# Cross-attention and quantised FFN on one core: token statistics, rounding of the tokens and the output additions of the first FFN are placed differently

## The chip, the cores and the metric

One core of one Trainium2 chip runs the whole program. The metric is device microseconds from start to end of one execution; lower is better. Engines are called PE (TensorE), DVE (VectorE), ACT (ScalarE), POOL (GpSimd) and SP (SyncE, which here only issues DMAs).

## The reference

Eight batches of 112 tokens x 256 features attend to 375 context rows with 16 heads of 16. Two layers follow each other; every step adds to the tokens through a tanh gate.

```python
x = x + tanh(g_xattn[0]) * L0_xattn(_layernorm(x), ctx, mask0, ...)     # LN of x and ctx again, softmax over 375
x = x + tanh(g_ffn[0])   * L0_ffn(_layernorm(x), clip_x, clip_down, w_gate, w_up, w_down)
x = x + tanh(g_xattn[1]) * L1_xattn(_layernorm(x), ctx, mask1, maskqk, ...)
x = x + tanh(g_ffn[1])   * L1_ffn(_layernorm(x), w_gate, w_up, w_down)
# L0_ffn: one scale for the whole tensor
def _act_fake_quant(x, clip_factor):
    scale = sigmoid(clip_factor) * max(abs(x)) / 127
    return clip(round(x / scale), -128, 127) * scale
h = _act_fake_quant(silu(gate) * up, clip_down[0])
return einsum('bsi,hi->bsh', h, _weight_fake_quant(w_down))
# L1_ffn: fp4 blocks of 16 along the last dimension, for tokens, hidden values and weights
```

The maximum over all tokens in the first FFN is a barrier: nothing of the FFN can be rounded before the last batch has left the attention. The second FFN quantises by blocks and works batch by batch.

## The kernel before, in words

Each engine has its own program; semaphores join them. The program has four stages: attention 0, first FFN, attention 1, second FFN. An attention is a software pipeline over the eight batches (`NB`). The order of work within a turn is written out by hand in `ORDER`, and in `DRAIN` for the turn after the last one, where only the last batch (number 7) is left: `T` is a group of transposed scores on PE followed by the exponential on ACT (12 of them for a batch), `PV` the weighted values on PE, `NV` and `nkh`/`nkm` the values and key parts of the next layer's first batch, `WT` the transposes of the first FFN's weights (PE, copied by DVE), `TV` the layer norm statistics of batches 0 to 6 on DVE (`token_moments`: seven `bn_stats`, seven `bn_aggr`), `TS` their inverse roots on ACT (`token_deviations`: Ln, then Exp), `E`, `D`, `G`, `OUT` the way from the attention sums over heads (`normalise_heads`) to the projection and to the addition to the tokens (`residual`). Every engine walks the same list and takes the items that concern it, in that order.

In `DRAIN` of the kernel before, DVE does `TV` behind `PV7`; after `D` it refines the inverse roots (`token_norms`), and in layer 0 normalises tokens 0 to 6 into `z` (L950) and takes their maximum (L956), in layer 1 clears `f_hq` (L1130) and quantises the tokens of batch 0 for the second FFN. Only then does it reach `OUT`, the residual of batch 7 (L1063).

Then, in the first FFN, batch 7 gets its statistics, its normalisation and maximum; the maximum is transposed and spread over the partitions by PE (`global_max`). DVE scales and clips all 2048 columns of `z` (L1154), adds the rounding constant (L1155) and subtracts it into `zq` (L1156). PE transposes `zq` (L1563), forms the output scale by matrices of ones (L1568), ACT and DVE copy one half of the features each to `zT` (L767, L1165), and PE does gate and up products in 12 steps (L1580), six blocks of features by two halves of the tokens. Down products (L1598) come per batch; for each, DVE multiplies the sums by the scale (L1193) and adds the result to the tokens (L1194, `y_done`). PE waits for `y_done` before it reuses a PSUM bank, after four batches. Between, DVE makes batch 0's statistics and its normalised tokens `xn` (L1200), and PE and ACT make its queries (`QX`, `Q`), which POOL splits into three bf16 parts (`split`, L524 and L529) and SP sends through DRAM to their rows.

Last, statistics of batches 1 to 7 on DVE, and attention 1 begins. There SP's queue holds in this order: queries of batch 0, constant rows (after `y_done` of all), context of batch 3, queries and keys of batch 1.

## Time and profile before

| | us |
|---|---|
| three runs | 600.47, 600.57, 604.8 |
| median | 600.57 |
| the profiled execution, own time | 605.35 |
| its span in the trace | 603.6 |
| PE / DVE / ACT / POOL busy | 487.9 / 386.1 / 251.3 / 133.6 |
| mean granted TensorE clock | 0.898 |

The profiled execution lasts 605.35 us, of which 1.75 us lie outside the span of its records. Times of the trace are microseconds from the span's start. The granted clock is the share of 2.4 GHz at which TensorE ran; 0.50 is 1.2 GHz. The drain of attention 0 runs from about 236 to 256, the first FFN from there to about 307, attention 1 to about 507, the second FFN to the end.

### The profile page before, as it was taken

The numbers are of one execution on the slowest core, as the hardware profiler recorded it, in microseconds if no ns is written. First come the engines' busy times: TensorE is split into PE (matmuls) and PEld (weight loads), VectorE is DVE, ScalarE is ACT, GpSimd is POOL, SyncE is SP. The second block draws the span as 40 slices with busy tenths as digits, with TensorE's granted clock in tenths as the row PEclk, the third lists the DMA queues.
The fourth block names the chain that finished last, engine by engine and source line by source line (L and its number), as shares of the span: only waits on it lengthen the run. The fifth ranks groups of instructions, "written<-read, shape, count | busy, mean of one in ns | idle before, by whom it ended". The sixth has DMA issues, their size and how long they took to land.

```text
span 603.6 us, 10735 instructions
## 1 busy us (share of the span) xinstructions
PE 487.9 (81%) x4003; PEld 329.3 (55%) x4003; DVE 386.1 (64%) x1196; ACT 251.3 (42%) x552; POOL 133.6 (22%) x147
## 2 busy tenths in 40 slices
PE   5658369999999888656657799999999985798984
PEld 2435246766666565434534567667667563465662
DVE  4357547988886753869956356556555546688972
ACT  3323126854865534336413335445445343122220
POOL 2212011365375434100022202202202000112120
PEclk8787569999999969859877799999999998989997
DMA  4877847546625630400036365474264100000000
GB/s 111 186 170 282 208 92 155 138 105 137 145 60 118 146 87 14 110 1 1 0 91 135 73 144 123 99 158 111 66 126 109 33 2 1 0 8 17 8 16 16
DMA packets 42343, 54.37 MB, mean 90 GB/s; under 512 B 19068, under 2 KB 35260, under 8 KB 40718
## 3 DMA queue, kind: packets, MB, share of 16 engines
q1 hardware_dynamic: 42018, 53.15, 38.1%
q8 instruction: 32, 0.52, 0.4%
q10 hardware_dynamic: 272, 0.52, 0.3%
q14 instruction: 21, 0.17, 0.1%
HBM read 40.53 MB, written 12.95 MB: 89 GB/s over the span
## 4 chain that ended last, share of the span: by engine, by line
PE 34%; issue 20%; DVE 16%; ACT 3%; POOL 1%; DMA 0%; POOLq 0%; SPq 0%; ACTq 0%; DVEq 0%
PE psum L1381 5%; PE psum L1626 4%; PE psum L1448 3%; PE psum L1435 3%; PE psum L1643 3%; PE psum L1417 3%; DVE arena L1010 2%; PE psum L1364 2%; PE psum L1481 2%; PE psum L1398 2%; PE psum L1314 1%; DVE arena L984 1%; DVE arena L1006 1%; PE psum L1634 1%; PE psum L1431 1%
## 5 line engine op out<-in xcount | busy, mean ns | idle before, releaser
L739 ACT ACTIVATE arena<-psum 125x448 f32<-125x448 f32 x192 | 94.0, 543 | 51.3 <-PE psum L1435 50.2
L1417 PE MATMUL psum<-arena 99*112 99x375 bf16 (+1 forms) x256 | 88.0, 359 | 32.1 <-issue 21.4
L1010 DVE CUSTOM_DVE_ANT_0 arena<-psum,maskqk 112x375 bf16<-112x375 f32 x128 | 68.4, 546 | 45.0 <-issue 43.7
L1006 DVE TENSOR_REDUCE arena<-psum 112x1 f32<-112x375 f32 x128 | 66.1, 543 | 34.2 <-PE psum L1417 31.7
L524 POOL TENSOR_TENSOR arena<-arena 128x750 f32<-128x750 f32 (+1 forms) x32 | 33.9, 1060 | 239.9 <-ACT arena L707 239.9
L1435 PEld LDWEIGHTS psum<-arena 102*125 102x125 bf16 x768 | 67.9, 142 | 14.0 <-ACT arena L739 3.7
L1435 PE MATMUL psum<-arena 102*125 102x112 bf16 x768 | 71.9, 226 | 1.9 <-ACT arena L739 1.9
L1417 PEld LDWEIGHTS psum<-arena 99*112 99x112 bf16 (+1 forms) x256 | 34.0, 136 | 60.4 <-issue 36.6
L1448 PE MATMUL psum<-arena 125*32 125x112 f32 x1536 | 58.8, 273 | 0.0
L1381 PE MATMUL psum<-arena,w_k 128*128 128x375 f32 x128 | 54.4, 553 | 1.4 <-DVE arena L973 1.4
L1398 PE MATMUL psum<-w_v,arena 128*125 128x256 f32 x192 | 53.4, 404 | 1.2 <-ACT arena L698 1.2
L698 ACT ACTIVATE arena<-psum 125x256 f32<-125x256 f32 x48 | 18.3, 382 | 74.1 <-PE psum L1398 74.0
L973 DVE SCALAR_TENSOR_TENSOR arena<-psum,b_k,arena 128x375 f32<-128x375 f32 x32 | 19.5, 608 | 40.3 <-PE psum L1381 37.7
L1398 PEld LDWEIGHTS psum<-w_v,arena 128*125 128x125 f32 x192 | 37.5, 204 | 13.0 <-issue 4.9
L1448 PEld LDWEIGHTS psum<-arena 125*32 125x32 f32 x1536 | 34.9, 112 | 16.2 <-issue 12.6
L1626 PE MATMUL psum<-wT,arena 128*112 128x352 f32 x128 | 41.3, 478 | 2.8 <-ACT arena L797 1.8
L529 POOL TENSOR_TENSOR arena<-arena 128x750 bf16<-128x750 f32 (+1 forms) x32 | 34.0, 1061 | 30.1 <-ACT arena L711 30.1
L1314 PE MATMUL psum<-identb 128*128 128x512 bf16 x117 | 35.7, 406 | 3.3 <-POOL identb L518 3.3
L1431 PE MATMUL psum<-identb,maskqk 112*125 112x448 bf16 x96 | 35.4, 369 | 1.1 <-DMA arena<-arena 0.6
L1381 PEld LDWEIGHTS psum<-arena,w_k 128*128 128x128 f32 x128 | 26.3, 221 | 14.7 <-issue 4.7
L711 ACT ACTIVATE arena<-arena 128x750 bf16<-128x750 f32 (+1 forms) x32 | 19.6, 611 | 34.6 <-POOL arena L524 34.5
L1626 PEld LDWEIGHTS psum<-wT,arena 128*112 128x112 f32 x128 | 23.4, 185 | 18.1 <-ACT arena L797 3.3
(193 smaller groups left out, 744.3 us busy)
## 6 DMA issues: line engine op xcount, KB each, us to landing
k_scr<-arena SPq DMA_DIRECT2D x48, 187.5 KB, 2.7
arena<-k_scr SPq DMA_DIRECT2D x16, 562.5 KB, 6.3
arena<-k_scr SPq DMA_DIRECT2D x16, 375.0 KB, 7.8
arena<-in_ctx_n SPq DMA_DIRECT2D x8, 375.0 KB
arena<-k_scr SPq DMA_DIRECT2D x16, 187.5 KB, 8.7
...
```

The source lines that it names most:

```text
L529: pool.tensor_tensor(parts[:, 2], rest, parts[:, 1], ALU.subtract).then_inc(s[low], 1)
L739: act.activation(pr[k % NP], t_bank[k % 2][0:KP, 0:GROUP * SQ], ACT.Exp).then_inc(s["p_ready"], 1)
L1006: dve.tensor_reduce(nmax[:, k:k + 1], s_bank[at_bank][0:SQ, 0:SK], AX.X, ALU.max, negate=True).then_inc(s["nmax_ready"], 1)
L1010: dve.tensor_tensor_reduce(masked[at_bank], s_bank[at_bank][0:SQ, 0:SK], maskqk[:, :], 1.0, -2 * INF, ALU.add, ALU.max, accum_out=nmax[:, ...
L1314: pe.matmul(bank, identb[:, 0, :], identb[:, :, :], start=True, stop=True)
L1381: last = pe.matmul(bank[:, 0:SK], w_k[l][:, kk, k * 128:k * 128 + 128], ctxT[:, kk, :], start=kk == 0, stop=kk == HALF - 1)
L1398: last = pe.matmul(bank[0:KP, 0:D], ctxT[:, kk, k * KP:(k + 1) * KP], w_v[l][:, kk, :], start=kk == 0, stop=kk == HALF - 1)
L1417: pe.matmul(s_bank[at % NS][0:SQ, 0:SK], qx[i][0:rows, k, :], kx[i][0:rows, k, :], start=True, stop=True).then_inc(s["s_mm"], 1)
L1431: pe.matmul(t_bank[k % 2][0:KP, 0:GROUP * SQ], maskqk[:, c * KP:(c + 1) * KP], identb[0:SQ, :, 0:SQ], start=True, stop=False, skip_group_c ...
L1435: last = pe.matmul(t_bank[k % 2][0:KP, j * SQ:(j + 1) * SQ], kx[i][0:ROWS_T, h, c * KP:(c + 1) * KP], qx[i][0:ROWS_T, h, :], start=not l, ...
L1448: last = pe.matmul(pv_bank[32 * j:32 * j + 32, g * SQ:(g + 1) * SQ], vx[i][:, c, GROUP * g + j, :], pr[k % NP][:, j * SQ:(j + 1) * SQ], st ...
L1626: last = pe.matmul(banks[2 * w + c][0:SQ, 0:NF // 2], f_zT[:, kk, :], wT1[w][:, kk * FP + c * (NF // 2):kk * FP + (c + 1) * (NF // 2)], st ...
```

## The change

`DRAIN` gets two items of its own for what hung on `D`: `ZN` (inverse roots of tokens 0 to 6 refined, then in layer 0 the normalised tokens, in layer 1 the clearing of `f_hq` and the quantisation of batch 0) and `ZM` (the maximum, layer 0). `TV` moves to the second place of the list, `TS` behind `T2`, `ZN` behind `NV2` in layer 0 and behind `T7` in layer 1, `ZM` behind `PV7`. The rounding of the tokens runs in two halves of the batches; ACT subtracts the constant for the first half, and PE, ACT and DVE handle the transposed tokens by halves of the batches too (ACT both copies of the first half, DVE both of the second). In the down stage DVE only multiplies, into four tiles in turn, and POOL adds to the tokens (`token_outputs`); in POOL's order these eight additions stand between the splits of batch 0's keys and queries for attention 1. The statistics of batch 0 wait for POOL's first addition, those of 1 to 7 for its eighth. Some semaphores are merged.

```diff
@@ -68,9 +68,9 @@
 SECOND = "XR X0 X1 QX Q K0"
 LAST_TURN = "S15 D W1 W2 A G OUT NK0 NK1"
 DRAIN = (
-    "T0 T1 NV0 T2 T3 PV0 PV1 nkh NV1 T4 T5 PV2 PV3 NV2 WT0 T6 T7 PV4 PV5 nkm WT1 T8 T9 WT2 PV6 PV7 TV WT3 T10 T11 PV8 PV9 "
-    "WT4 PV10 PV11 E WT5 TS D G OUT",
-    "T0 T1 T2 T3 PV0 PV1 T4 T5 PV2 PV3 T6 T7 PV4 PV5 T8 T9 PV6 PV7 TV T10 T11 PV8 PV9 PV10 PV11 E TS D G OUT",
+    "T0 TV T1 NV0 T2 TS T3 PV0 PV1 nkh NV1 T4 T5 PV2 PV3 NV2 ZN WT0 T6 T7 PV4 PV5 nkm WT1 T8 T9 WT2 PV6 PV7 ZM WT3 T10 T11 PV8 PV9 "
+    "WT4 PV10 PV11 E WT5 D G OUT",
+    "T0 TV T1 T2 TS T3 PV0 PV1 T4 T5 PV2 PV3 T6 T7 ZN PV4 PV5 T8 T9 PV6 PV7 T10 T11 PV8 PV9 PV10 PV11 E D G OUT",
 )
 
 
...
@@ -288,6 +288,7 @@
         zT = take(128, [HALF, NB * SQ], BF16)
         sil = [take(128, [NB * SQ // 2]) for _ in range(2)]
         yt = [take(SQ, [D]) for _ in range(2)]
+        yts = yt + [t[0:SQ, 0:D] for t in sil]
         sd_bc = take(SQ, [D])
         diag = take(128, [HALF, 128])
 
...
@@ -349,9 +350,9 @@
             for t, n in ((graw[:, :], "scal"), (vecs, "vecs")):
                 sp.dma_start(t, a[n]).then_inc(small_loaded, 16)
             sp.dma_start(x[:, 0:2, :], a["x"][:, 0:2, :]).then_inc(x_loaded, 16)
-            sp.wait_ge(one_row, 2)
-            sp.dma_start(one_scr[0], m_one).then_inc(one_stored, 16)
-            sp.dma_start(one_scr[1], m_zero).then_inc(one_stored, 16)
+            sp.wait_ge(ident_ready, 2)
+            sp.dma_start(one_scr[0], m_one).then_inc(mask_rows_stored, 16)
+            sp.dma_start(one_scr[1], m_zero).then_inc(mask_rows_stored, 16)
...
@@ -443,9 +444,8 @@
             sp.wait_ge(mask_rows_ready, 1)
             sp.dma_start(keep_scr.rearrange("l b n -> b l n"), m_rows[:, 0:2, :]).then_inc(mask_rows_stored, 16)
             sp.dma_start(fill_scr, m_rows[:, 2:5, :]).then_inc(mask_rows_stored, 16)
-            sp.wait_ge(mask_rows_stored, 32)
+            sp.wait_ge(mask_rows_stored, 64)
             load_keep(0, 0)
-            sp.wait_ge(one_stored, 32)
             for i in range(2):
                 constant_rows(0, i)
             sp.dma_start(w_raw[:, :, 2 * D:4 * D], a["w_attn0"][:, :, 2 * D:4 * D]).then_inc(rest_loaded, 16)
...
@@ -507,12 +507,12 @@
 
         @block.gpsimd
         def _(pool):
-            pool.memset(m_one, 1.0).then_inc(one_row, 1)
-            pool.memset(m_zero, 0.0).then_inc(one_row, 1)
+            pool.memset(m_one, 1.0).then_inc(ident_ready, 1)
...
@@ -527,6 +527,12 @@
                 if n:
                     pool.wait_ge(s[stored], n * 48)
                 pool.tensor_tensor(parts[:, 2], rest, parts[:, 1], ALU.subtract).then_inc(s[low], 1)
+
+            def token_outputs():
+
+                for b in range(NB):
+                    pool.wait_ge(g0["y_scaled"], b + 1)
+                    pool.tensor_tensor(x[:, b, :], x[:, b, :], yts[b % len(yts)], ALU.add).then_inc(g0["y_done"], 1)
 
             for l in range(2):
                 s = attn[l]
...
@@ -584,6 +589,7 @@
                     pool.wait_ge(s["kl_ready"], NB)
                     pool.wait_ge(s["k_stored"], NB * 48)
                     split(attn[1], 0, k32, kparts, kr, "kh_ready", "kr_ready", "km_ready", "kl_ready", "k_stored")
+                    token_outputs()
                     pool.wait_ge(s["q_stored"], NB * 48)
                     split(attn[1], 0, q32, qparts, qr, "qh_ready", "qr_ready", "qm_ready", "ql_ready", "q_stored")
 
@@ -763,8 +769,12 @@
 
             token_deviations(TAIL_NORM[0] + 1, NB - 1, NB)
             load_functions(SILU_SET)
+            act.wait_ge(g0["zclip_ready"], 1)
+            act.activation(zq[:, 0:NB // 2], z[:, 0:NB // 2], ACT.Copy, bias=-ROUND_INT).then_inc(g0["zqa_ready"], 1)
             act.wait_ge(g0["zT_mm"], 1)
-            act.activation(zT[:, 0, :], banks[0].bitcast(BF16)[:, 0:NB * SQ], ACT.Copy).then_inc(g0["zT0_ready"], 1)
+            for kk in range(HALF):
+                act.activation(zT[:, kk, 0:NB * SQ // 2], banks[kk].bitcast(BF16)[:, 0:NB * SQ // 2], ACT.Copy
+                               ).then_inc(g0["zT0_ready"], 1)
             for n in range(2 * FC):
                 act.wait_ge(g0["gate_mm"], n + 1)
                 if n >= 2:
...
@@ -1120,12 +1130,13 @@
                             token_moments(0, NB - 1)
                         elif kind == "D":
                             normalise_heads(n)
-                            if turn == NB:
-                                token_norms(TAIL_NORM[l], 0, NB - 1)
-                            if turn == NB and l == 0:
+                        elif kind == "ZM":
+                            normalised_maximum(0, NB - 1)
+                        elif kind == "ZN":
+                            token_norms(TAIL_NORM[l], 0, NB - 1)
+                            if l == 0:
                                 normalised_tokens(0, NB - 1)
-                                normalised_maximum(0, NB - 1)
-                            elif turn == NB:
+                            else:
 
                                 dve.memset(f_hq, 0.0).then_inc(g1["pad_ready"], 1)
                                 dve.wait_ge(g1["pad_ready"], 1)
@@ -1135,9 +1146,9 @@
 
             def global_max(n, parts, scale_of, scale, inverse):
 
-                dve.wait_ge(g0["colT_mm"], n + 1)
-                dve.tensor_reduce(gm[0:1, 1:2], prep[1][0:1, 0:parts], AX.X, ALU.max).then_inc(g0["max_ready"], 1)
-                dve.wait_ge(g0["bc_mm"], n + 1)
+                dve.wait_ge(g0["max_mm"], 2 * n + 1)
+                dve.tensor_reduce(gm[0:1, 1:2], prep[1][0:1, 0:parts], AX.X, ALU.max).then_inc(g0["col_ready"], 1)
+                dve.wait_ge(g0["max_mm"], 2 * n + 2)
                 chain(dve.tensor_scalar(scale, prep[1][:, 1:2], scale_of, 1.0 / QMAX, ALU.mult, ALU.mult))
                 chain(dve.reciprocal(inverse, scale))
 
...
@@ -1151,19 +1162,26 @@
             normalised_maximum(NB - 1, NB)
             dve.tensor_tensor(gm[0:SQ, 0:1], gm[0:SQ, 17:18], gm[0:SQ, 18:19], ALU.max).then_inc(g0["col_ready"], 1)
             global_max(0, SQ, gates[:, 4:5], gm[:, 2:3], gm[:, 3:4])
-            chain(dve.tensor_scalar(zr, z, gm[0:SQ, 3:4], QMAX, ALU.mult, ALU.min))
-            chain(dve.tensor_scalar(z, zr, -QMAX - 1.0, ROUND_INT, ALU.max, ALU.add))
-            dve.tensor_scalar(zq, z, ROUND_INT, None, ALU.subtract).then_inc(g0["zq_ready"], 1)
+            for h in range(2):
+                part = slice(h * NB // 2, (h + 1) * NB // 2)
+                chain(dve.tensor_scalar(zr[:, part], z[:, part], gm[0:SQ, 3:4], QMAX, ALU.mult, ALU.min))
+                last = dve.tensor_scalar(z[:, part], zr[:, part], -QMAX - 1.0, ROUND_INT, ALU.max, ALU.add)
+                if h == 0:
+                    last.then_inc(g0["zclip_ready"], 1)
+                else:
+                    chain(last)
+                    dve.tensor_scalar(zq[:, part], z[:, part], ROUND_INT, None, ALU.subtract).then_inc(g0["zq_ready"], 1)
 
             dve.tensor_scalar(s_w0[0][:, :], s_w0[0][:, :], gm[:, 2:3], None, ALU.mult)
             dve.tensor_scalar(s_w0[1][:, :], s_w0[1][:, :], gm[:, 2:3], None, ALU.mult)
             for f in range(HALF):
                 last = dve.tensor_scalar(diag[:, f, :], ident[:, :], s_w0[2][:, f:f + 1], None, ALU.mult)
             chain(last)
-            dve.tensor_copy(gm[0:1, 13:14], gm[0:1, 2:3]).then_inc(g0["diag_ready"], 1)
+            dve.tensor_copy(gm[0:1, 13:14], gm[0:1, 2:3]).then_inc(g0["zq_ready"], 1)
             dve.wait_ge(g0["zT_mm"], 2)
-            dve.tensor_copy(zT[:, 1, :], banks[1].bitcast(BF16)[:, 0:NB * SQ]).then_inc(g0["zT1_ready"], 1)
             NH = NB * SQ // 2
+            for kk in range(HALF):
+                dve.tensor_copy(zT[:, kk, NH:], banks[2 + kk].bitcast(BF16)[:, 0:NH]).then_inc(g0["zT1_ready"], 1)
             for n in range(2 * FC):
                 f, hf = divmod(n, 2)
                 dve.wait_ge(g0["up_mm"], n + 1)
@@ -1190,15 +1208,17 @@
                     dve.tensor_scalar(hq[:, :, cols], hT[:, :, cols], ROUND_INT, None, ALU.subtract).then_inc(g0["hq_ready"], 1)
             for b in range(NB):
                 dve.wait_ge(g0["down_mm"], b + 1)
-                chain(dve.tensor_tensor(yt[b % 2], banks[b % 4][0:SQ, 0:D], sd_bc, ALU.mult))
-                dve.tensor_tensor(x[:, b, :], x[:, b, :], yt[b % 2], ALU.add).then_inc(g0["y_done"], 1)
-                dve.wait_ge(g0["y_done"], b + 1)
-                if b == 0:
+                if b >= len(yts):
+                    dve.wait_ge(g0["y_done"], b + 1 - len(yts))
+                dve.tensor_tensor(yts[b % len(yts)], banks[b % 4][0:SQ, 0:D], sd_bc, ALU.mult).then_inc(g0["y_scaled"], 1)
+                if b == 1:
+                    dve.wait_ge(g0["y_done"], 1)
                     token_moments(0, 1)
-                elif b == 1:
+                elif b == 2:
                     token_norms(NORM["first_1"], 0, 1)
                     dve.tensor_scalar(xn, x[:, 0, :], x_mv[:, 0, 0:1], ln_r[:, 0:1], ALU.subtract, ALU.mult
                                       ).then_inc(attn[1]["xn_ready"], 1)
+            dve.wait_ge(g0["y_done"], NB)
             token_moments(1, NB)
             token_norms(NORM["rest_1"], 1, NB)
 
...
@@ -1548,31 +1568,33 @@
                             prep_step(l, kind, k, n)
 
             def global_max(n, parts):
-                pe.wait_ge(g0["col_ready"], n + 1)
-                pe.transpose(prep[1][0:1, 0:parts], gm[0:parts, 0:1], ident[0:parts, 0:parts]).then_inc(g0["colT_mm"], 1)
-                pe.wait_ge(g0["max_ready"], n + 1)
-                pe.matmul(prep[1][:, 1:2], ones[0:1, :], gm[0:1, 1:2], start=True, stop=True).then_inc(g0["bc_mm"], 1)
+                pe.wait_ge(g0["col_ready"], 2 * n + 1)
+                pe.transpose(prep[1][0:1, 0:parts], gm[0:parts, 0:1], ident[0:parts, 0:parts]).then_inc(g0["max_mm"], 1)
+                pe.wait_ge(g0["col_ready"], 2 * n + 2)
+                pe.matmul(prep[1][:, 1:2], ones[0:1, :], gm[0:1, 1:2], start=True, stop=True).then_inc(g0["max_mm"], 1)
 
             attention(0)
 
 
             global_max(0, SQ)
-            pe.wait_ge(g0["zq_ready"], 1)
-            for kk in range(HALF):
-                for b in range(NB):
-                    last = pe.transpose(banks[kk].bitcast(BF16)[:, b * SQ:(b + 1) * SQ], zq[:, b, kk * 128:kk * 128 + 128],
-                                        identb[0:SQ, 0, 0:SQ])
+            for h, ready in ((0, "zqa_ready"), (1, "zq_ready")):
+                pe.wait_ge(g0[ready], 1)
+                for kk in range(HALF):
+                    for b in range(NB // 2):
+                        last = pe.transpose(banks[2 * h + kk].bitcast(BF16)[:, b * SQ:(b + 1) * SQ],
+                                            zq[:, h * NB // 2 + b, kk * 128:kk * 128 + 128], identb[0:SQ, 0, 0:SQ])
                 last.then_inc(g0["zT_mm"], 1)
-            pe.wait_ge(g0["diag_ready"], 1)
+            pe.wait_ge(g0["zq_ready"], 2)
             for f in range(HALF):
                 last = pe.matmul(banks[6][0:SQ, f * 128:f * 128 + 128], ones[:, 0:SQ], diag[:, f, :], start=True, stop=True)
             last.then_inc(g0["sd_mm"], 1)
-            pe.wait_ge(g0["zT0_ready"], 1)
-            pe.wait_ge(g0["zT1_ready"], 1)
+            pe.wait_ge(g0["zT0_ready"], HALF)
             pe.wait_ge(wT_ready[0], 6)
             NH = NB * SQ // 2
             for n in range(2 * FC):
                 f, hf = divmod(n, 2)
+                if n == 1:
+                    pe.wait_ge(g0["zT1_ready"], HALF)
                 if n >= 3:
                     pe.wait_ge(g0["h_ready"], n - 2)
                 for w, name, off in ((0, "gate_mm", 0), (1, "up_mm", 1)):
```

## Rows read from the trace of the kernel before

**Rows 1.** The chain of waits, in order of time (start us, us, what):
```profile
250.80 2.36 DVE arena L950 x7
253.18 2.03 DVE gm L956
255.24 0.49 DVE x L1063
...
264.33 1.68 PE psum L1563 x16
```

**Rows 2.** Timeline, drain of attention 0 (start, us, engine, line, operation, [idle before, releaser]):
```profile
236.84 0.61 DVE L973 SCALAR_TENSOR_TENSOR arena<-psum,b_k,arena 128x375 f32<-128x375 f32 x1 [1.62 <-PE psum L1381]
...
238.49 0.97 ACT L739 ACTIVATE arena<-psum 125x448 f32<-125x448 f32 x2
...
240.05 0.62 PE L1435 MATMUL psum<-arena 102*125 102x112 bf16 x8
...
245.31 2.38 DVE L835 BATCH_NORM_STATS2 x_stat<-x 112x6 f32<-112x256 f32 x7
...
248.33 0.30 ACT L624 ACTIVATE x_std<-x_mv,eps_col 112x7 f32<-112x7 f32 x1
...
249.58 0.25 DVE L1054 RECIPROCAL arena<-psum 112x16 f32<-112x16 f32 x1
...
251.50 1.57 PE L1481 MATMUL psum<-w_o,arena 128*112 128x256 f32 x4
```

**Rows 3.** Timeline, rounding of the tokens and start of the gate products:
```profile
260.47 1.29 DVE L1154 TENSOR_SCALAR arena<-arena,gm 112x2048 f32<-112x2048 f32 x1
...
265.30 0.92 ACT L767 ACTIVATE arena<-psum 128x896 bf16<-128x896 bf16 x1 [7.04 <-PE psum L1563]
...
266.77 5.08 PE L1580 MATMUL psum<-arena 128*128 128x448 bf16 x20
...
290.17 1.32 ACT L780 ACTIVATE arena<-arena 128x1344 bf16<-128x1344 f32 x1 [1.97 <-DVE arena L1185]
```

**Rows 4.** Timeline, down stage, DVE and POOL:
```profile
296.44 0.41 DVE L1200 TENSOR_SCALAR arena<-x,x_mv,ln_r 112x256 f32<-112x256 f32 x1
...
301.43 0.61 POOL L524 TENSOR_TENSOR arena<-arena 128x224 f32<-128x224 f32 x1 [55.30 <-ACT arena L707]
...
301.45 0.87 DVE L1194 TENSOR_TENSOR x<-x,arena 112x256 f32<-112x256 f32 x1
...
302.81 0.62 DVE L1194 TENSOR_TENSOR x<-x,arena 112x256 f32<-112x256 f32 x1
```

**Rows 5.** Timeline, second FFN, POOL beside DVE:
```profile
512.06 0.62 POOL L595 TENSOR_TENSOR arena<-arena 112x256 f32<-112x256 f32 x1 [3.88 <-DVE arena L1261]
...
512.09 0.61 DVE L850 SCALAR_TENSOR_TENSOR x_nt<-x_nt,x_std 112x1 f32<-112x1 f32 x1
```

**Rows 6.** Timeline, SP's placing of batch 0's queries, and the first scores of attention 1:
```profile
304.87 1.25 SPq L398 DMA_DIRECT2D arena<-q_scr  x3
...
312.98 0.21 PEld L1417 LDWEIGHTS psum<-arena 96*112 96x112 bf16 x1 [0.29 <-DMA arena<-one_scr]
```

**Rows 7.** Timeline, drain of attention 1 and start of the second FFN:
```profile
492.86 0.98 ACT L739 ACTIVATE arena<-psum 125x448 f32<-125x448 f32 x2 [0.28 <-PE psum L1435]
...
493.34 0.58 DVE L838 BATCH_NORM_AGGREGATE x_mv<-x_stat 112x2 f32<-112x6 f32 x7
...
503.59 1.12 PE L1481 MATMUL psum<-w_o,arena 128*112 128x256 f32 x4
...
507.33 0.48 DVE L1063 SCALAR_TENSOR_TENSOR x<-psum,gates,x 112x256 f32<-112x256 f32 x1
...
510.77 6.99 PE L1626 MATMUL psum<-wT,arena 128*112 128x352 f32 x16 [1.84 <-ACT arena L797]
```

**Rows 8.** Windows: length, busy us and count by engine, granted clock, DMA share, GB/s:
```profile
210.00:212.00 2.00, 0.20 (x1) 0.00 (x0) 0.29 (x1) 0.00 (x0) 1.92 (x3) 1.00 0.79 179
216.00:222.00 6.00, 6.00 (x70) 4.00 (x68) 3.79 (x8) 2.57 (x6) 1.35 (x2) 0.50 0.08 27
240.00:243.00 3.00, 3.00 (x47) 2.46 (x46) 0.38 (x1) 1.98 (x6) 1.51 (x1) 1.00 0.20 67
```

16 lines of the change are left out of this document (8 added, 8 removed).

## Prediction, made before the change was run

> **What bounds the kernel now.** I read the page's busy shares first: TensorE is the busiest engine, but the change touches only seams, where one batch or none keeps it fed. So the chain of waits decides. In the first seam the chain leaves PE and runs through DVE for work on tokens 0 to 6: seven normalisations, then one maximum, and only behind them the residual of batch 7 at 255.24 [rows 1]. The timeline shows why that is waste: the last projection ran from 251.50 for 1.57 [rows 2], so its sums lay ready at 253.07 and waited 2.17 for DVE. Next stretch: DVE rounds all tokens from 260.47 on, PE transposes at 264.33 for 1.68 and the gate products begin at 266.77 [rows 1, 3]; PE stands still during the rounding. In the down stage DVE scales and adds; its last addition ends at 303.43, twice lengthened beside POOL [rows 4]. The second seam has the pattern of the first: projection done at 504.71, residual at 507.33 because the quantisation of batch 0 is ahead of it, gate products at 510.77 [rows 7].
>
> **Drain of attention 0.** DVE is free at 237.45 (236.84 + 0.61), where TV now starts instead of at 245.31. Its statistics took until ACT's Ln at 248.33, 3.0 in all [rows 2], so var is ready at about 240.5. Here the change adds a wait: ACT holds TS behind T2. T2 and T3 are the pair at 238.49, 0.49 each [rows 2], so ACT would stand from 238.97 to 240.5, then do Ln and Exp (0.30 and, as the smaller of the two, about 0.2 to 0.3) and reach T3 at about 241.05 instead of 238.98. Queued behind it on ACT are T3, nkh, the values' copy, T4, T5. The one who waits is PE: T4 and T5 run at 240.05 for 0.62, and T5 needs T3's exponential (four buffers in turn, two score banks). T5 moves from 240.36 to 241.6, 1.25 later. PE has no slack in this stretch (3.00 busy of 3.00 [rows 8]), so all behind it moves by 1.25 to 1.35, the last transposition of the heads too. Before, DVE reached that at 249.58 because three weight copies were still ahead of it; PE had finished at about 249.0, so 0.5 of the delay vanishes in an existing wait. The heads then start at about 250.4, 0.8 late. ZN (2.36) and ZM (2.03) go into DVE's idle time: norms from 241.1, z done by 244.0, the weight copies 244 to 246.7, ZM until 248.8, the last three copies by 250.3. They just fit; if they didn't, each 0.1 over costs 0.1. From the heads to the projection's end nothing changes, 3.5 (249.58 to 253.07), or 3.05 if PE's clock is still full there, since the four products then take the 1.12 of [rows 7] instead of 1.57. The residual starts at 253.5 to 253.9 instead of 255.24: between -1.3 and -1.75, taken as **-1.4**, nearer the row of this seam.
>
> **Rounding.** Count from t = 260.47. A full pass is 1.29 [rows 3], a half at least 0.65 and at most 0.8 (0.65 plus a start of the size of the smallest DVE rows, 0.15); I take 0.72. DVE's two passes of the first half end at t+1.45. ACT's subtraction over 1024 columns, from 1.32 for 1344 [rows 3], costs 1.0 to 1.1: t+2.5. Eight transposes, half of 1.68: t+3.4. Meanwhile DVE has done three more half passes, t+3.65 (before, three full ones, t+3.8: DVE itself gains little, since more instructions start). PE's second eight end at t+4.5. ACT copies the two first-half pieces; 0.92 for 896 columns [rows 3] gives 0.46 to 0.6 each, so by t+4.6, DVE its two by t+5.4, needed only by the second product step. The scale products come behind the transposes and took the 0.76 between 266.01 and 266.77: gate starts at t+5.3 instead of t+6.3. The diagonal tiles behind zq on DVE must be ready at t+4.5 and just are; late ones would cost 0.2. Bounds 0 and -1.1, taken as **-0.9**.
>
> **Down stage.** Taken from DVE's chain are eight additions, given to POOL: the price for exactly this shape, 112x256 f32 on POOL, is 0.62 [rows 5], against 0.42 to 0.87 on DVE. Batch 0's statistics start 0.2 later (POOL ends its sum at 294.6), but DVE no longer has an addition between, so the norms could start on time at 295.9. There the third POOL addition runs, and the trace shows what a DVE instruction with two SBUF inputs does beside one: 0.61 instead of 0.16, ending with POOL's [rows 5]. So xn, 296.44 to 296.85 before [rows 4], ends at 296.9 to 297.3, and PE's queries and the last down products behind it move by the same 0 to 0.4. At the end stand scale and POOL addition of batch 7: 302.7 without the collision, 303.1 with it, against 303.43. The splits of the queries no longer lie beside DVE's additions, where they cost 0.87 - 0.42 and 0.62 - 0.42. Between -0.75 and -0.2 (+0.2 if every scale were slowed as well); taken as **-0.4**, with the collision, as its row is the nearest one. In prose and outside the sum: the Trainium skill (SBUF — State Buffer, Who interferes with whom) says that a DVE instruction with two SBUF inputs contends with a GpSimd one that reads SBUF, and one with a single SBUF input doesn't; by that rule the scaling, which reads PSUM and one tile, isn't slowed and the sum stays at -0.4. The same skill (Perfetto Trace Analysis, Optimizing Scalar/DVE Operations) warns that moving work from DVE to GpSimd "might not help", since they share a port; by it this part would be the rival below.
>
> POOL's queue: the split of batch 0's queries, at 301.43 before, stands behind the eighth addition, at 303.1. ACT's middle part, POOL's second, SP's store and placing follow, so SP places them at about 306.6 instead of 304.87; landed 3 later, about 310 to 311. Scores read them at 312.98 [rows 6]. I cost this at 0; it is the cover of 1.5 to 2 us, and beyond it every us costs one. SP's constant rows and the next context slip too, but PE wants batch 1's rows only after its keys, made later. Merged semaphores and the prologue: the same conditions in the same order, 0.
>
> **Drain of attention 1.** TV was already reached by DVE at 490.92, since it is idle, and ended at 493.92 (493.34 + 0.58) [rows 7]. TS behind T2 makes ACT wait there: T2 ends at 493.35, T3 starts at 494.5 instead, PE's T5 at 495.05 instead of 494.12: +0.95, again without slack. ZN fits in DVE's idle drain. The residual can follow the projection: 504.71 + 0.05 + 0.95 = 505.7 instead of 507.33 [rows 7]: **-1.6**. Behind it stand the same steps as now (statistics, Ln, Exp, ACT's table, copy) up to the gate products, so this part arrives whole. Bounds -1.4 and -1.9; if TensorE were still at full clock for the gate products, their 16 in 6.99 at half clock [rows 7] would shrink by up to 2.
>
> **Sum.** -1.4 - 0.9 - 0.4 - 1.6 = -4.3. The profiled execution would go from 605.35 to 601.05. That execution lies 4.8 above the median of the runs shown, and the change is a difference, so I take it off the median: 600.57 - 4.3 = **596.3**, 0.7% faster. A measurement of this kernel can tell about 1%, 6 us, from no change, so this is mostly "same".
>
> **Rivals.**
> Drain clock (slower than before). The added stop of PE in the drain of attention 0, 1.25 us at 240.4, is answered by the clock. For: after PE's near idle 2 us at 210 the clock went to 0.50 and stayed there, with PE busy all the time, for over ten us; 70 instructions took 6.00 at 0.50, 47 took 3.00 at full clock [rows 8]. Against: in that case the near standstill was longer and deeper (0.20 busy of 2.00), where the added stop has a full pace before and behind it. It decides from a fall before about 246. Price: some 8 us of PE work left, by these counts a third to a full length more, +5 to +8, so 601 to 604; middle 602.8. Chance 0.06.
> POOL no help. Each of POOL's additions also holds up scales, statistics and xn of DVE as in 0.87 against 0.42: three on the path, 3 x 0.45 = +1.35 instead of -0.4. Gives 598. For: rows 4. Against: there both inputs were in SBUF, and the statistics have one. Chance 0.10.
> Seams don't pay. The two waits on ACT cost their whole 2.07 and 1.15 or more, DVE's queue overflows before the heads, and the rounding gains nothing: -4.3 + 0.8 + 0.9 + 0.7 = -1.9, some 598.7 to 600.5. For: the margins of 0.1 in DVE's queue. Chance 0.11.
> Clock given back (faster). The shorter standstill of PE before the gate products of the second FFN (3.5 instead of 6.1 us) leaves it at full clock, or the first FFN's products reach it sooner: -1.5 to -2.5 more, 594. For: the products ran at half clock before [rows 7] after a standstill that the change cuts nearly by half; against: they start only 1.6 sooner, and the standstill stays several us long. Chance 0.15.
> Forecast as summed: 0.58, with 594.5 to 598.5 as its own range.
>
> **Range and chances.** 593 to 601.5: it takes in the clock given back, POOL no help and the seams that don't pay, and leaves out the drain clock's upper part and a median that falls on the upper of the three runs shown (604.8), together under 0.2. Faster by over 1% (under 594.6): most of the clock case and a rim of the forecast, 0.19. Slower by over 1%: only disturbances on top of the drain clock, 0.03. Within: 0.78.
>
> **What would show it.** In the drain of attention 0: seven statistics at about 237.5, ACT idle for 1.5 before an Ln at 240.5, T3 at 241, the residual right behind the projection at 253.5 to 254. Then eight transposes beside DVE's rounding, gate products 5.3 behind the first pass. POOL with eight additions of 0.62 and one DVE norm step drawn out beside the third. SP's placing of batch 0's queries landed before the first scores. In the drain of attention 1: Ln at 493.9 in place of T3, the residual at once behind the projection. It is wrong if the granted clock in the drains differs from 1.00, if the weight copies are what the heads wait for, or if scores of attention 1 wait for rows.

## The result and the profile after

| | before | changed |
|---|---|---|
| executions | 19 | 19 |
| median us | 603.97 | 599.52 |
| lowest, highest | 599.87, 607.03 | 596.52, 606.82 |
| ratio, 95% interval | | 0.9938 (0.9911 to 0.9965) |
| profiled execution, span | 605.35, 603.6 | 606.82, 605.0 |

The changed kernel is 0.6% faster, 3.7 us of 603.97, with an interval that leaves 1 out. The ratio is one of means and leaves out the changed kernel's slow execution of 606.82 us; the two medians lie 4.45 apart. The first profile of the changed kernel is of that slowest execution, longer than the profile of before; so times since the start can't be set beside each other, and below each stretch is measured between two events of the same trace. A second profile of the same kernel (run changed_again) stands beside it.

The drain of attention 0 in the changed kernel's timeline (columns as in [rows 2]):

```profile
238.97 0.62 PE L1455 MATMUL psum<-arena 102*125 102x112 bf16 x8
...
239.39 0.98 ACT L745 ACTIVATE arena<-psum 125x448 f32<-125x448 f32 x2 [5.48 <-PE psum L1455]
...
239.70 2.38 DVE L845 BATCH_NORM_STATS2 x_stat<-x 112x6 f32<-112x256 f32 x7
...
242.72 0.30 ACT L630 ACTIVATE x_std<-x_mv,eps_col 112x7 f32<-112x7 f32 x1 [1.35 <-DVE x_mv L848]
...
243.74 0.44 PE L1455 MATMUL psum<-arena 102*125 102x112 bf16 x4 [0.97 <-ACT arena L745]
243.90 3.64 DVE L960 TENSOR_SCALAR arena<-x,x_mv,ln_r 112x256 f32<-112x256 f32 x7
...
248.97 2.01 DVE L966 TENSOR_REDUCE gm<-arena 112x1 f32<-112x1792 f32 x1
...
252.56 0.26 DVE L1064 RECIPROCAL arena<-psum 112x16 f32<-112x16 f32 x1
...
254.50 1.12 PE L1501 MATMUL psum<-w_o,arena 128*112 128x256 f32 x4
255.65 0.48 DVE L1073 SCALAR_TENSOR_TENSOR x<-psum,gates,x 112x256 f32<-112x256 f32 x1 [2.37 <-PE psum L1501]
```

The events that the prediction named are there, 2.2 to 2.3 later in this trace, whose first scores come at 238.97 and not at 236.63. ACT stands idle for 1.35 before its Ln, and PE for 0.97 before T3's exponential: the new wait. The maximum is out of the way by 250.98. The residual comes 0.03 behind the projection's end at 255.62 (in [rows 2] and [rows 1] it came 2.17 behind it), and the projection took 1.12 as in [rows 7], not 1.57, because TensorE still had its full clock. Not foreseen: the seven normalisations took 3.64 in place of the 2.36 of [rows 1]. POOL's split of the keys (1.51 from 244.58) ran beside them.

Rounding and gate products in the same kernel (timeline):

```profile
260.88 0.75 DVE L1167 TENSOR_SCALAR arena<-arena,gm 112x1024 f32<-112x1024 f32 x1
...
262.40 1.06 ACT L773 ACTIVATE arena<-arena 112x1024 bf16<-112x1024 f32 x1 [3.72 <-DVE arena L1168]
...
263.51 1.96 PE L1584 MATMUL psum<-identb,arena 112*128 112x112 bf16 x16 [3.12 <-ACT arena L773]
...
266.37 4.92 PE L1602 MATMUL psum<-arena 128*128 128x448 bf16 x20
```

From the first pass to the first gate product 5.49 instead of 6.30 [rows 3]. A half pass costs 0.69 to 0.75, ACT's subtraction for the first half 1.06.

The down stage of the same kernel (timeline):

```profile
292.94 0.75 DVE L1213 TENSOR_TENSOR arena<-psum,arena 112x256 f32<-112x256 f32 x2
...
293.43 1.41 POOL L535 TENSOR_TENSOR x<-x,arena 112x256 f32<-112x256 f32 x2 [43.79 <-DVE arena L1213]
...
295.22 0.72 POOL L535 TENSOR_TENSOR x<-x,arena 112x256 f32<-112x256 f32 x1 [0.38 <-DVE arena L1213]
295.43 0.53 DVE L859 SCALAR_TENSOR_TENSOR x_nt<-x_mv,x_std 112x1 f32<-112x1 f32 x1 [0.29 <-ACT x_std L632]
...
296.38 0.41 DVE L1219 TENSOR_SCALAR arena<-x,x_mv,ln_r 112x256 f32<-112x256 f32 x1
...
298.56 1.89 PE L1384 MATMUL psum<-arena,w_q 128*128 128x112 f32 x8
...
300.24 2.56 PE L1620 MATMUL psum<-arena 128*112 128x256 bf16 x12
...
303.34 0.72 POOL L535 TENSOR_TENSOR x<-x,arena 112x256 f32<-112x256 f32 x1 [0.35 <-DVE arena L1213]
304.02 0.61 POOL L524 TENSOR_TENSOR arena<-arena 128x224 f32<-128x224 f32 x1
304.10 2.39 DVE L845 BATCH_NORM_STATS2 x_stat<-x 112x6 f32<-112x256 f32 x7 [0.83 <-POOL x L535]
```

The norm step beside POOL's third addition is drawn out to 0.53, from 0.16 in the kernel before: the forecast collision. A POOL addition takes 0.70 to 0.72, not 0.62. The last two batches' products took 2.56 on PE, at half clock. From the first scale to the last statistics 11.16 passed, against 9.97 before: in this trace this step went the other way.

The drain of attention 1 (timeline):

```profile
495.14 0.39 PE L1455 MATMUL psum<-arena 102*125 102x112 bf16 x4
...
497.92 0.30 ACT L630 ACTIVATE x_std<-x_mv,eps_col 112x7 f32<-112x7 f32 x1 [0.55 <-DVE x_mv L848]
...
506.47 0.26 DVE L1064 RECIPROCAL arena<-psum 112x16 f32<-112x16 f32 x1 [2.85 <-PE psum L1477]
...
508.41 1.12 PE L1501 MATMUL psum<-w_o,arena 128*112 128x256 f32 x4
509.56 0.48 DVE L1073 SCALAR_TENSOR_TENSOR x<-psum,gates,x 112x256 f32<-112x256 f32 x1 [2.38 <-PE psum L1501]
...
513.01 6.68 PE L1648 MATMUL psum<-wT,arena 128*112 128x352 f32 x16 [2.50 <-ACT arena L807]
...
519.78 0.89 DVE L1244 TENSOR_TENSOR arena<-psum,arena 112x704 f32<-112x704 f32 x1 [4.66 <-PE psum L1648]
```

Again the residual follows the projection at once; in [rows 7] it followed 2.62 later. Gate products come 3.45 behind the residual, as before (3.44).

The stretches in us, each read from the timelines as the difference of two starts, with the mean granted clock in brackets for the stretches in which it differs (the first and the sixth hold several levels; theirs isn't given):

| stretch | before | changed | changed_again |
|---|---|---|---|
| start to first transposed scores of drain 0 | 236.63 | 238.97 | 234.71 |
| from there to the heads' reciprocal | 12.95 | 13.59 | 13.59 |
| reciprocal to residual of batch 7 | 5.66 (0.72) | 3.09 (1.00) | 3.09 (1.00) |
| first rounding pass to first gate product | 6.31 | 5.48 | 5.48 |
| down stage, first scale to last statistics | 9.97 (0.83) | 11.16 (0.69) | 9.95 (0.83) |
| scores of attention 1 to its drain | 177.6 | 180.9 | 179.0 |
| drain 1: first scores to reciprocal | 10.48 | 11.33 | 11.33 |
| reciprocal to residual | 5.68 | 3.09 | 3.09 |
| second FFN: gate products to hidden values | 7.09 (0.71) | 6.77 (0.75) | 7.58 (0.67) |

The events of the column "before" that [rows 1] to [rows 8] don't show (timelines of the kernel before: first scores of drain 0, first scale and last statistics of the down stage, first scores and reciprocal of drain 1, first hidden values of the second FFN):

```profile
236.63 0.62 PE L1435 MATMUL psum<-arena 102*125 102x112 bf16 x8
...
293.50 0.42 DVE L1193 TENSOR_TENSOR arena<-psum,arena 112x256 f32<-112x256 f32 x1
...
303.47 2.39 DVE L835 BATCH_NORM_STATS2 x_stat<-x 112x6 f32<-112x256 f32 x7
...
491.17 0.39 PE L1435 MATMUL psum<-arena 102*125 102x112 bf16 x4
...
501.65 0.26 DVE L1054 RECIPROCAL arena<-psum 112x16 f32<-112x16 f32 x1 [7.73 <-PE psum L1457]
...
517.86 0.89 DVE L1224 TENSOR_TENSOR arena<-psum,arena 112x704 f32<-112x704 f32 x1 [4.97 <-PE psum L1626]
```

### The profile page after: what moved, and what is told of

Read it like the earlier page. It is cut to its first block, busy times and chain, and to the rows that moved or that the text cites. A ratio compares the mean times of both kernels' runs of the same rounds, so it can differ in the third digit from the quotient of the medians.

```text
span 605.0 us, 10739 instructions
## 1 busy us (share of the span) xinstructions
PE 493.2 (82%) x4003; PEld 332.1 (55%) x4003; DVE 385.7 (64%) x1191; ACT 252.2 (42%) x554; POOL 139.1 (23%) x155
## 3 DMA queue, kind: packets, MB, share of 16 engines
HBM read 40.53 MB, written 12.95 MB: 88 GB/s over the span
## 4 chain that ended last, share of the span: by engine, by line
PE 32%; issue 22%; DVE 16%; ACT 3%; POOL 1%; POOLq 0%; ACTq 0%; DVEq 0%
PE psum L1401 5%; PE psum L1648 4%; PE psum L1665 3%; DVE arena L1020 3%; PE psum L1468 3%; PE psum L1455 3%; PE psum L1501 2%; PE psum L1437 2%; PE psum L1384 2%; PE psum L1334 2%; DVE arena L1016 1%; PE psum L1418 1%; DVE arena L994 1%; DVE arena L983 1%; DVE x_stat L845 1%
## 5 line engine op out<-in xcount | busy, mean ns | idle before, releaser
L1455 PEld LDWEIGHTS psum<-arena 102*125 102x125 bf16 x768 | 69.7, 145 | 15.4 <-ACT arena L745 4.6
L1455 PE MATMUL psum<-arena 102*125 102x112 bf16 x768 | 73.5, 229 | 2.7 <-ACT arena L745 2.7
L1418 PE MATMUL psum<-w_v,arena 128*125 128x256 f32 x192 | 51.5, 393 | 1.0 <-ACT arena L704 0.9
L1418 PEld LDWEIGHTS psum<-w_v,arena 128*125 128x125 f32 x192 | 35.9, 195 | 12.1 <-issue 4.7
L1334 PE MATMUL psum<-identb 128*128 128x512 bf16 x117 | 37.3, 421 | 3.3 <-POOL identb L518 3.3
```

The costliest lines, as they stand in the source:

```text
L1334: pe.matmul(bank, identb[:, 0, :], identb[:, :, :], start=True, stop=True)
L1418: last = pe.matmul(bank[0:KP, 0:D], ctxT[:, kk, k * KP:(k + 1) * KP], w_v[l][:, kk, :], start=kk == 0, stop=kk == HALF - 1)
L1455: last = pe.matmul(t_bank[k % 2][0:KP, j * SQ:(j + 1) * SQ], kx[i][0:ROWS_T, h, c * KP:(c + 1) * KP], qx[i][0:ROWS_T, h, :], start=not l, ...
```

## Experiments

All ratios are to the kernel before on the same chip, with 95% intervals; stretches are those of the table. Each stretch is read from the one profiled execution of its run. In the diffs, `...` stands for lines left out.

### adds_on_dve: the changed kernel with the additions on DVE

```diff
-                    token_outputs()
...
-                dve.tensor_tensor(yts[b % len(yts)], banks[b % 4][0:SQ, 0:D], sd_bc, ALU.mult).then_inc(g0["y_scaled"], 1)
+                chain(dve.tensor_tensor(yt[b % 2], banks[b % 4][0:SQ, 0:D], sd_bc, ALU.mult))
+                dve.tensor_tensor(x[:, b, :], x[:, b, :], yt[b % 2], ALU.add).then_inc(g0["y_done"], 1)
...
```

The first line is POOL's. The statistics and norms of batch 0 go back to their places of before, too.

> The changed kernel with the additions of the down stage back on DVE, drains and rounding as changed. In the changed kernel's profile the down stage (first scale to the statistics of batches 1 to 7) took 11.16 against 9.97 before. Theory A (POOL's additions cost: latency to and from POOL, and xn later): the stage is back at 9.9 to 10.1 here, and the kernel is 1 to 1.2 us faster than the changed one, ratio to before about 0.992. Theory B (the 1.2 us came from TensorE's half clock in that one execution, POOL's additions are worth the forecast -0.4): the stage takes 9.9 to 11.2 according to the clock, and the kernel is 0.4 slower than the changed one, ratio 0.995.

Ratio 0.9921 (0.9884 to 0.9958), not to be told from the changed kernel's. Down stage 10.58 at a mean clock of 0.68, where the changed kernel took 11.16 at 0.69; its two ends in this run's timeline:

```profile
291.15 0.42 DVE L1210 TENSOR_TENSOR arena<-psum,arena 112x256 f32<-112x256 f32 x1
...
301.74 2.38 DVE L844 BATCH_NORM_STATS2 x_stat<-x 112x6 f32<-112x256 f32 x7
```

So at equally low clock POOL's additions cost 0.6, as far as one trace with DVE's additions at this clock can say. Neither theory holds whole: with the additions on DVE the stage is still 0.6 longer than before, at 0.68 instead of 0.83. That this part is the clock's is borne out by drain0_only below, with the same code in the stage: 8.78 at 1.00. The drains are the changed kernel's to 0.01.

### pool_adds_only: the kernel before with the additions on POOL

```diff
+                    token_outputs()
...
-                chain(dve.tensor_tensor(yt[b % 2], banks[b % 4][0:SQ, 0:D], sd_bc, ALU.mult))
-                dve.tensor_tensor(x[:, b, :], x[:, b, :], yt[b % 2], ALU.add).then_inc(g0["y_done"], 1)
+                dve.tensor_tensor(yts[b % len(yts)], banks[b % 4][0:SQ, 0:D], sd_bc, ALU.mult).then_inc(g0["y_scaled"], 1)
...
```

The first line is POOL's, between the splits of batch 0's keys and queries, as in the changed kernel.

> The kernel before with the additions of the down stage on POOL alone (drains and rounding as before). Theory A (POOL costs): down stage from the first scale to the last statistics 10.7 to 11.2 against 9.97, whatever the clock does; whole kernel +1, ratio 1.002. Theory B (clock): with the clock as in the profile of before, 9.6; whole kernel -0.4. In both xn comes 0.4 to 0.5 later than before, by the norm step that is drawn out beside POOL's third addition.

Ratio 0.9990 (0.9955 to 1.0024): nothing that the time can tell. Down stage 11.24 at 0.70, so this trace alone would speak for theory A; but its clock wasn't the 0.83 of the profile of before, and fill_down below takes the reading back. xn comes 3.87 behind the first scale instead of 3.35, as forecast.

### fill_down: the changed kernel with TensorE kept busy in the down stage

```diff
+                keep_clock({2: 5, 4: 5}.get(b, 0), banks[4])
...
                 if b == 4:
+                    keep_clock(5, banks[4])
                     prep_step(1, "QX", 0, 0)
```

`keep_clock(n, bank)` does n products of 512 columns into a bank that nobody reads: 5 before batch 2, 5 before batch 4 and 5 before the queries of batch 0.

> The changed kernel with 5 products of 512 columns that nobody reads put on TensorE in each of three of its waits in the down stage (before batches 2 and 4 and before the queries of batch 0). Theory B' (the lengthening to 11.16 is mostly the half clock): the granted clock stays 1.00 in the stage, queries and last down products take 1.5 to 2 less, the stage from the first scale to the last statistics takes 8.3 to 9.3, with additions on POOL. Theory A (POOL's latencies bound it): it stays above 10.5 though the clock is full. Whole kernel -2 against the changed one, ratio 0.990.

Down stage 8.82, with the additions on POOL. Windows over the stretch from 296 to 302, in the kernel before, the changed kernel and this one (length, busy us and count by engine, clock, DMA share, GB/s):

```profile
296.00:302.00 6.00, 4.63 (x28) 4.38 (x28) 5.02 (x14) 1.35 (x4) 0.57 (x1) 0.72 0.00 0
```

```profile
296.00:302.00 6.00, 5.15 (x25) 5.15 (x26) 2.05 (x7) 1.35 (x4) 2.13 (x3) 0.50 0.00 0
```

```profile
296.00:302.00 6.00, 4.83 (x39) 3.92 (x37) 3.03 (x9) 1.35 (x4) 3.77 (x6) 1.00 0.04 10
```

In the first row DVE (third pair of figures) is busy for 5.02 of 6, in the second for 2.05, and the stage was no shorter: DVE had been freed, and PE at 0.50 had become what DVE waited for (in the changed kernel its last two scales start 2.54 and 0.65 after it fell idle, released by L1620). In the third row the clock is 1.00. The first scale, the last products and the end of the stage in its timeline:

```profile
293.33 0.75 DVE L1213 TENSOR_TENSOR arena<-psum,arena 112x256 f32<-112x256 f32 x2
...
299.36 1.47 PE L1621 MATMUL psum<-arena 128*112 128x256 bf16 x12
...
300.71 1.40 POOL L535 TENSOR_TENSOR x<-x,arena 112x256 f32<-112x256 f32 x2 [0.92 <-DVE arena L1213]
...
302.15 2.39 DVE L845 BATCH_NORM_STATS2 x_stat<-x 112x6 f32<-112x256 f32 x7 [0.86 <-POOL x L535]
```

The products take 1.47 against 2.56, and the stage 8.82 against 11.16. So 2.3 of the 11.16 were half clock. The whole kernel: ratio 0.9927 (0.9892 to 0.9961), in the expected direction but not to be told from the changed kernel.

### drain0_only and drain1_only: the kernel before with one changed drain list

```diff
-    "T0 T1 NV0 T2 T3 PV0 PV1 nkh NV1 T4 T5 PV2 PV3 NV2 WT0 T6 T7 PV4 PV5 nkm WT1 T8 T9 WT2 PV6 PV7 TV WT3 T10 T11 PV8 PV9 "
-    "WT4 PV10 PV11 E WT5 TS D G OUT",
+    "T0 TV T1 NV0 T2 TS T3 PV0 PV1 nkh NV1 T4 T5 PV2 PV3 NV2 ZN WT0 T6 T7 PV4 PV5 nkm WT1 T8 T9 WT2 PV6 PV7 ZM WT3 T10 T11 PV8 PV9 "
+    "WT4 PV10 PV11 E WT5 D G OUT",
```

That is the list of drain0_only; in its drain 1 the new item ZN stands right behind D, which is the order of before. In drain1_only the other list is exchanged in the same way.

> The kernel before with the changed drain list for attention 0 alone (TV first, TS behind T2, ZN, ZM); drain 1, rounding and additions as before. The prediction's step: first transposed scores to the residual of batch 7 shrinks from 18.61 to 17.2 (the changed kernel's profile had 16.68). T3's exponential 2.1 later, the head transposes 0.6 to 0.8 later. Rival (the stop of PE brings the clock down): granted clock 0.50 before the heads, stretch longer than 18.6. Whole kernel -1.4 to -1.9 us, ratio about 0.997.

> The kernel before with the changed drain list for attention 1 alone. The prediction's step: from the first exponentials' scores to the residual of batch 7, 16.40 before, becomes 14.8 (the changed kernel's profile had 14.66), and the second FFN starts as much sooner. Rival (it is given back by a longer half-clock run of the gate products): the 16 gate products take more than 6.99. Whole kernel -1.6, ratio about 0.997.

Drain 0 alone: 13.58 and 3.09, sum 16.67 against 18.61; ratio 0.9943 (0.9912 to 0.9974), that is 1.6 to 5.4 us faster, which takes in the 1.9 of the stretch. The clock stayed at 1.00 up to the residual, so the rival's fall didn't come. This run also gives the down stage with additions on DVE at full clock: 8.78. Drain 1 alone: 11.33 and 3.70 (clock 0.81, so the projection was slower), sum 15.03 against 16.16; ratio 0.9973 (0.9935 to 1.001). Its gate products took longer to the first hidden values, 7.73 against 7.09, at 0.65: part of this seam's gain was given back by the clock in this execution, which is what the rival said, though changed_again and the changed kernel show 7.58 and 6.77 for the same code.

### rounding_only: the changed kernel with drains and additions as before

```diff
-    "WT4 PV10 PV11 E WT5 D G OUT",
...
+    "WT4 PV10 PV11 E WT5 TS D ZN ZM G OUT",
...
-                    token_outputs()
...
-                dve.tensor_tensor(yts[b % len(yts)], banks[b % 4][0:SQ, 0:D], sd_bc, ALU.mult).then_inc(g0["y_scaled"], 1)
+                chain(dve.tensor_tensor(yt[b % 2], banks[b % 4][0:SQ, 0:D], sd_bc, ALU.mult))
+                dve.tensor_tensor(x[:, b, :], x[:, b, :], yt[b % 2], ALU.add).then_inc(g0["y_done"], 1)
...
```

> The changed kernel with drains and additions as before: rounding in halves and the merged semaphores alone. The prediction's step: first rounding pass to first gate product 5.4 to 5.5 instead of 6.3, and nothing else moves; whole kernel -0.8, ratio about 0.9985, not to be told from 1 by the time. Rival (it is given back because the second product step waits for DVE's two copies or the clock comes back later): the stretch from the first gate product to the first scaling of the hidden values grows from 18.94 by as much.

First pass to first gate product 5.48, against 6.31; from there to the scaling of the hidden values 18.96, against 18.94: not given back. Ratio 0.9998 (0.9963 to 1.0032), so 0.8 us is below what the time can tell.

### late_roots and late_roots_again: the changed kernel with TS later

```diff
-    "T0 TV T1 NV0 T2 TS T3 PV0 PV1 nkh NV1 T4 T5 PV2 PV3 NV2 ZN WT0 T6 T7 PV4 PV5 nkm WT1 T8 T9 WT2 PV6 PV7 ZM WT3 T10 T11 PV8 PV9 "
+    "T0 TV T1 NV0 T2 T3 PV0 PV1 nkh NV1 TS T4 T5 PV2 PV3 NV2 ZN WT0 T6 T7 PV4 PV5 nkm WT1 T8 T9 WT2 PV6 PV7 ZM WT3 T10 T11 PV8 PV9 "
...
-    "T0 TV T1 T2 TS T3 PV0 PV1 T4 T5 PV2 PV3 T6 T7 ZN PV4 PV5 T8 T9 PV6 PV7 T10 T11 PV8 PV9 PV10 PV11 E D G OUT",
+    "T0 TV T1 T2 T3 PV0 PV1 TS T4 T5 PV2 PV3 T6 T7 ZN PV4 PV5 T8 T9 PV6 PV7 T10 T11 PV8 PV9 PV10 PV11 E D G OUT",
```

> The changed kernel with TS later in both drains: behind NV1 in attention 0, behind PV1 in attention 1, when the statistics are ready. Theory (ACT's wait for the statistics is what lengthens both drains): ACT doesn't stand before its Ln, the heads' reciprocal comes 12.9 instead of 13.59 behind the first transposed scores in attention 0 and 10.5 to 10.6 instead of 11.33 in attention 1, so -0.6 and -0.8: whole kernel 1.4 faster than the changed one, ratio about 0.991. Rival (another item of the lists moved the heads: the weight copies behind ZN and ZM on DVE): 13.5 and 10.5.

> The changed kernel with TS later, once more, on the same chip as the changed kernel itself. Theory: 1.5 us, 0.25%, faster than it (12.92 + 3.09, 10.48 + 3.09 in the drains), so its ratio to before is 0.9985 to 0.996 of the changed kernel's; the first ratio, 0.9866 from six runs, was partly chance.

ACT in the drain of attention 0, between the first scores and the heads' reciprocal (timeline of late_roots):

```profile
235.07 0.62 PE L1455 MATMUL psum<-arena 102*125 102x112 bf16 x8
...
238.69 0.38 ACT L704 ACTIVATE arena<-psum 125x256 f32<-125x256 f32 x1
...
238.97 0.29 ACT L630 ACTIVATE x_std<-x_mv,eps_col 112x7 f32<-112x7 f32 x1
239.29 0.21 ACT L632 ACTIVATE x_std<-x_std 112x7 f32<-112x7 f32 x1
239.40 0.96 ACT L745 ACTIVATE arena<-psum 125x448 f32<-125x448 f32 x2
...
247.99 0.25 DVE L1064 RECIPROCAL arena<-psum 112x16 f32<-112x16 f32 x1
```

No idle time is shown before the Ln. The reciprocal comes 12.92 and 10.48 behind the first scores instead of 13.59 and 11.33, in both runs: before had 12.95 and 10.48, so ACT's wait was the whole lengthening, and the edit takes 0.67 + 0.85 = 1.5 from the changed kernel. Ratios 0.9866 (0.9815 to 0.9916, 6 executions) and 0.9939 (0.9905 to 0.9973, 12 executions). The two barely meet; the changed kernel beside the second gave 0.9954 (0.9923 to 0.9986), 0.15% away and not to be told from it. So the first was in good part chance; what is shown of this edit is the 1.5 us in the stretches.

### late_roots_dve_adds_fill and late_roots_fill: candidates

```diff
+            keep_clock(12, banks[4])
             global_max(0, SQ)
+            keep_clock(10, banks[4])
...
+            keep_clock(22, banks[4])
             attention(1)
...
             transpose_z(0)
+            keep_clock(8, banks[4])
```

Both have the edits of late_roots and the three fillers of fill_down too; the first has those of adds_on_dve.

> A candidate better than both: changed drains with TS later, rounding in halves, additions on DVE, and products that nobody reads in TensorE's waits at the seams (12 and 10 around the first maximum, 5 before three steps of the down stage, 22 before attention 1, 8 before the second FFN's first gate products). If all gains add: -1.9 - 0.6 - 0.8 - 1.7 - 0.8 against before from the four edits, and 1 to 2 each from full clock in the first gate products, the down stage, the opening of attention 1 and the second FFN's first products: -9 to -12, ratio 0.980 to 0.985. If a filler run ends after its wait, the seam grows instead: ratio 0.99 or more.

> The candidate with additions on POOL as changed, TS later, and the products that nobody reads. If POOL's additions are worth 0.3 at full clock: down stage 8.8 against 9.08 of the candidate with additions on DVE, all else equal, ratio 0.983 to 0.987, not to be told from the other candidate by the time. If fillers pay beyond the later TS, it beats the kernel with the later TS alone when both are compared with before on this chip.

Ratios 0.9864 (0.9829 to 0.99), additions on DVE, and 0.9897 (0.9847 to 0.9946), on POOL, from 6 executions each; both lie above the expected 0.980 to 0.985 and 0.983 to 0.987, though their intervals reach into these. Medians 598.69 against 606.41 and 598.17 against 604.08. At full clock the down stage takes 9.08 and 8.83, first pass to gate products 5.02, the second FFN's start 5.08 instead of 7.09, and the opening of attention 1 (last statistics to first scores) 7.82 in the second instead of 10.07. In the first that opening ran at 0.82 and took 9.28. Both kernels beat the kernel before. Over the later TS alone (late_roots against the first, late_roots_again against the second) only 0.0 and 0.4% show in the ratios, since in these two traces other stretches were longer: the drain of attention 1 to its reciprocal ran partly at half clock (13.52 at 0.75, 11.96 at 0.86, instead of 10.48), and from its first scores to its drain attention 1 took 179.2 and 180.1, where both runs with the later TS alone have 177.2. Whether the fillers bring that about or it is chance stays open.

### changed_again

No edit.

> The changed kernel once more, unedited, to see how much of its time is chance. Theory (chance lies in the clock of stretches that the change doesn't touch): the seams come out as in its first profile, drain 13.59 + 3.09 and 11.33 + 3.09, rounding 5.48, within 0.02 where the clock is the same; the way to the first drain (236.63 before, 238.97 after) and attention 1 differ by up to some us, and the down stage lies between 8.8 and 11.2 with the clock. Ratio 0.991 to 0.9965 again.

Ratio 0.9954 (0.9923 to 0.9986). The two drains and the rounding repeat to 0.01; the down stage (9.95 at 0.83, 11.16 at 0.69) and the rest don't.

## Why the prediction was right or wrong

**Baseline and resolution (wrong).** This is the step that failed: "the change is a difference, so I take it off the median: 600.57 - 4.3", and "a measurement of this kernel can tell about 1%, 6 us, from no change, so this is mostly 'same'". The median of three stood near the kernel's lower edge: 19 executions gave 603.97 on that chip, 3.4 more, and the medians on the three others were 604.57, 606.41 and 604.08. The predicted time of 596.3 was 3.2 too low for that reason; the difference itself, -4.3, measured -3.7 by the ratio and -4.45 by the medians. And with 19 executions on each side the interval reaches only 0.27% to either side of the ratio. So a change of 0.6% was resolved as faster, where the forecast took everything under 1% for no change that can be told and put 0.78 on it.

**Where the spread comes from.** Apart from some merged semaphores no edit touches the way to the first drain, yet it took 231.66 to 239.19 over the thirteen profiles, and 231.80 to 237.72 over the four whose kernels keep the prologue of before. Windows over 216 to 222 in the profiles of changed and pool_adds_only; the row of before stands in [rows 8]:

```profile
216.00:222.00 6.00, 6.00 (x62) 4.33 (x61) 3.83 (x9) 2.81 (x7) 0.00 (x0) 0.50 0.23 83
```

```profile
216.00:222.00 6.00, 6.00 (x109) 4.51 (x108) 5.09 (x12) 4.04 (x9) 1.62 (x2) 1.00 0.30 113
```

TensorE is busy all the time in all three; in pool_adds_only it does 109 instructions, in the others 70 (before) and 62 (changed). The granted clock was 0.50 from about 214 to 228 in before, to 234 in changed, and 1.00 in pool_adds_only, whose first drain starts at 231.80, 4.8 and 7.2 sooner than theirs. Eleven of the thirteen profiles have this half-clock stretch, of differing length; pool_adds_only and late_roots_again don't. The clock goes with the spread of whole executions as well: of the 23 executions of the kernel before beside changed_again, the five fastest (599.05 to 600.32) had a mean clock of 0.909 to 0.912, and four of the five slowest (606.25 to 607.89) 0.896 to 0.898. The changed kernel's profile has one more such stretch in attention 1:

```profile
477.00:483.00 6.00, 6.00 (x55) 4.20 (x55) 2.21 (x12) 2.42 (x5) 0.00 (x0) 0.50 0.01 4
```

It goes with the 180.9 of the table. The trace of before had shown this stretch [rows 8]; the prediction used it for a rival and not for what it says of the median of three.

**Drain of attention 0.** The mechanism came as forecast: ACT's wait, the stop of PE, a part of it hidden behind the weight copies, the residual freed. Forecast +0.8 and -2.2 to -2.6, measured +0.64 and -2.57. Together that is -1.93 where -1.4 was taken, and a little beyond the stated -1.3 to -1.75. PE's delay was mis-sized (T5 1.04 later, not 1.25), and the sum was taken nearer the half clock of [rows 2] while the projection kept its full clock (1.12). The price of ZN's normalisations was too low, 3.64 for 2.36, and found room.

**Rounding.** Forecast -0.9, measured -0.8, with transposes and gate products in the forecast order.

**Down stage (the mis-sized term).** Forecast -0.4. The sum looked at DVE and POOL and took PE's times from the old trace. Measured at full clock: additions on POOL, with fillers, 8.82 and 8.83; on DVE 8.78 without fillers and 9.08 with them; that is nothing to -0.25. At a mean clock of about 0.7: 11.16, 11.24 and 11.27 on POOL, 10.58 on DVE, +0.6; at 0.83: 9.95 and 10.14 on POOL, 9.97 to 10.02 on DVE, nothing. POOL's chain at the end is shorter by 0.6 (from the last product to the statistics 1.30 instead of 1.93), xn is later by 0.5 (3.86 for 3.35), at the upper end of the forecast 0 to 0.4 and just beyond it: 0.37 by the collision, and 0.13 because the norms didn't start on time. With TensorE at half clock and the additions on DVE (adds_on_dve) DVE's chain at the end is only 1.02, because each batch's scale and addition are done before the next products arrive; so there POOL's shorter chain gains nothing and the later xn remains. That this is why the sign turns with the clock is argued from these stretches; the +0.6 itself rests on one trace with DVE's additions. The Trainium skill's rule on contention (SBUF — State Buffer, Who interferes with whom) held in this stage: beside POOL's additions the norm step with two SBUF inputs grew from 0.16 to 0.53, the scaling from PSUM kept its 0.42. The Trainium skill's warning that moving work from DVE to GpSimd "might not help" (Perfetto Trace Analysis, Optimizing Scalar/DVE Operations) agrees with the outcome; the port that it names is 0.37 of the 0.5 by which xn is late.

**Queries behind POOL's additions.** SP placed them 3.36 behind the start of the last statistics instead of 1.40, and the time from there to the first scores was 10.14 (10.07 before); in late_roots_fill, with the same order, 7.82. Hidden, as forecast, by more than was needed.

**Drain of attention 1.** Forecast +0.95 and -2.6, sum -1.6; measured +0.85 and -2.59, sum -1.74. The mechanism and the size came as forecast. What follows, to the first hidden values, moved by -0.3 to +0.6 with the clock.

**Sum.** -1.93 - 0.83 - 1.74 from the three steps, and 0 to +0.6 from the fourth, make -3.9 to -4.5, against 3.7 measured (interval 2.1 to 5.4) and 4.3 forecast. **Rivals:** the drain clock didn't fall in the drain of attention 0 in any of the nine profiles with its new list, except at its very end in one (late_roots_fill, 0.81 in the last stretch); drain 1 ran below 1.00 in some. "POOL no help" came true in its outcome, no gain, but not by its mechanism: the held-up step was one norm step (+0.37), not three additions' worth on the path. "Seams don't pay" is refuted by -1.93, -0.83 and -1.74. "Clock given back" didn't come: the second FFN's gate products still ran at 0.75 and 0.67; its price was sound, as with fillers at full clock they took 5.08 instead of 7.09.
